# Moving the transpose of the end stage's normalised rows behind the fourth up product

### Which function is being tuned?

```python
h = tok(x)                              # W rows of 4 context tokens, summed, + b: (16, 512, 1024)
a = layernorm(h) @ Win.T + bin          # (16, 512, 128)
for l in range(4):
    y = silu(layernorm(a) * w + b)
    a = a + sconv(y) * sc_lin           # a complex recurrence along the sequence
    y = layernorm(a) * w + b
    y = silu(y @ W1[l].T + b1)          # "up": 128 -> 512
    a = a + y @ W2[l].T + b2            # "down": 512 -> 128
h = h + layernorm(a) @ Wout.T + bout    # "project": 128 -> 1024
h = h + layernorm(h) @ (W + lora).T + bias   # "end": 1024 -> 1024
```

### What was edited?

TensorE's `z_end` in the steps 2 to 7 of a round that has a feed-forward now stands behind `up(3)`; before, it stood behind `up(1)`. No instruction is added or removed, and the other engines' lists are the same.

```diff
                         up(0)
                         up(1)
                         if r.ffn_first(k):
                             z_last()
-                        if r.end(k) and not r.last(k):
-                            z_end()
                         up(2)
                         down(0)
                         if r.end(k) and k == 0:
                             project()
                         up(3)
+                        if r.end(k) and not r.last(k):
+                            z_end()
                         down(1)
                         down(2)
                         down(3).then_inc(f_f2, 1)
```

### Where does the old version spend its time?

The page is one execution under the profiler, slowest core; times in us unless marked ns, Lnnn a source line. Parts: engine busy times, 40 slices in busy tenths (PEclk is TensorE's granted clock), DMA queues, the critical chain, the costliest instruction groups (busy, mean ns, idle before and its releaser), DMA issues.

```text
span 1766.1 us, 21484 instructions
## 1 busy us (share of the span) xinstructions
PE 1550.6 (88%) x7059; PEld 805.8 (46%) x7059; DVE 1342.6 (76%) x3224; ACT 528.6 (30%) x723; POOL 918.8 (52%) x957
## 2 busy tenths in 40 slices
PE   3478867779986899989998999899989998999999
PEld 2344434344443445444544454445544554455444
DVE  7637486858875888888887888788978897877553
ACT  3222323333322333333332333333333332223200
POOL 5724554247773666556664666466656664322100
PEclk8699988899998999999999999999999999999999
DMA  9977996347964567747683777377747773000011
GB/s 225 228 254 217 297 228 129 94 116 146 214 133 99 99 133 141 152 88 141 135 158 69 148 136 158 68 153 143 151 80 136 144 148 72 24 25 25 30 42 48
DMA packets 82421, 230.76 MB, mean 131 GB/s; under 512 B 8572, under 2 KB 19076, under 8 KB 81416
## 3 DMA queue, kind: packets, MB, share of 16 engines
q0 software_dynamic: 39168, 146.82, 46.8%
q1 hardware_dynamic: 41416, 79.45, 12.4%
q10 hardware_dynamic: 1728, 3.15, 0.5%
HBM read 191.63 MB, written 54.55 MB: 139 GB/s over the span
## 4 chain that ended last, share of the span: by engine, by line
DVE 28%; PE 22%; DMA 20%; POOL 15%; issue 10%; ACT 4%; SPq 0%; POOLq 0%; DVEq 0%; ACTq 0%
DMA G<-comb_hi,idx_hi 5%; DVE conv L1325 5%; DMA out<-AR 5%; POOL G L426 4%; PE TF L916 4%; DVE st_e L1157 3%; DVE AR L1299 3%; PE FW L722 3%; POOL rs_c L476 3%; DMA G<-tok_wt,idx_sb 2%; POOL rs_f L476 2%; DMA G<-tok_w 2%; DVE ezT L1312 2%; DMA G<-ptab,idx_sb 2%; DMA G<-comb_lo,idx_sb 2%
## 5 line engine op out<-in xcount | busy, mean ns | idle before, releaser
L899 PE MATMUL FO<-we,ezT 128*128 128x512 f16 x1024 | 394.3, 385 | 0.0
L898 PE MATMUL FO<-we,ezT 128*128 128x512 f16 x1024 | 394.2, 385 | 0.0
L900 PE MATMUL FO<-we,ezT 128*128 128x512 f16 x1024 | 394.2, 385 | 0.0
L916 PE MATMUL TF<-fg,w 128*128 128x512 f32 x512 | 241.9, 595 | 0.0
L625 ACT ACTIVATE conv<-TC,par 128x512 f32<-128x512 f32 x64 | 49.8, 778 | 466.0 <-PE TC L722 466.0
L426 POOL DMA_INDIRECT G<-comb_lo,idx_sb x80 | 138.9, 1736 | 89.9 <-ACT G L554 37.2
L426 POOL DMA_INDIRECT G<-comb_hi,idx_hi x96 | 158.2, 1648 | 48.2 <-issue 26.0
L1325 DVE TENSOR_TENSOR_SCAN conv<-sm,conv 128x512 f32<-128x512 f32 x128 | 175.2, 1409 | 10.4 <-POOL conv L530 10.1
L426 POOL DMA_INDIRECT G<-tok_wt,idx_sb x80 | 132.1, 1651 | 75.0 <-DMA G<-tok_wt,idx_sb 42.4
L679 ACT ACTIVATE fg<-F1a,b1p,sm 128x512 f32<-128x512 f32 x128 | 99.5, 777 | 229.0 <-PE F1a L821 228.6
L1312 DVE SCALAR_TENSOR_TENSOR ezT<-FW,ezT 128x1024 f16<-128x1024 f32 x64 | 78.3, 1224 | 111.0 <-ACT ezT L684 110.7
(11 more groups left out here) (234 smaller groups left out, 2931.6 us busy)
## 6 DMA issues: line engine op xcount, KB each, us to landing
out<-AR SPq DMA_DIRECT2D x58, 256.0 KB, 4.2
out<-oh SPq DMA_DIRECT2D x58, 256.0 KB, 3.1
we<-tok_w SPq DMA_DIRECT2D x8, 1024.0 KB, 16.9
G<-tok_w SPq DMA_DIRECT2D x8, 1024.0 KB, 12.8
comb_hi<-tok_wt SPq DMA_DIRECT2D x6, 1024.0 KB
comb_lo<-tok_wt SPq DMA_DIRECT2D x6, 1024.0 KB
we<-ffn_wt SPq DMA_DIRECT2D x4, 1024.0 KB, 8.4
comb_hi<-tok_wt SPq DMA_DIRECT2D x2, 1028.0 KB
```

Of the source, the lines that this page charges most:

```text
L898: mm(FO[:, o], zh, we[:, v, 0, o], start=v == 0, stop=False)
L899: mm(FO[:, o], zh, we[:, v, 1, o], start=False, stop=False)
L900: last = mm(FO[:, o], zl, we[:, v, 0, o], start=False, stop=v == VC - 1)
L916: return mm(TF[:, :], w2[:, Lf, c, :], fg[:, c, :], start=c == 0, stop=c == FC - 1)
```

### How fast was the old version?

| what | value |
| --- | --- |
| time, median of 3 runs | 1767.44 us (1764.19 to 1767.62) |
| the profiled execution's own time | 1768.32 us |
| its span | 1766.1 us |
| TensorE (PE) busy | 1550.6 us, 88% |
| VectorE (DVE) busy | 1342.6 us, 76% |
| GpSimd (POOL) busy | 918.8 us, 52% |
| ScalarE (ACT) busy | 528.6 us, 30% |
| TensorE from 728 to 892 us, in mid-kernel | 153.32 of 164 us busy, granted clock 0.99 |
| chain of waits, by engine | DVE 28%, PE 22%, DMA 20%, POOL 15%, issue 10%, ACT 4% |

### Faster or slower?

Run time stayed within half a per cent, down by 0.4%.

| | before | after |
| --- | --- | --- |
| time, median of 6 runs | 1765.28 us (1760.41 to 1767.62) | 1757.22 us (1756.18 to 1760.29) |
| ratio of the times, 95% interval | | 0.996 (0.9943 to 0.9977) |
| span of the profiled execution | 1766.1 us | 1754.1 us |

The change makes the kernel 8.1 us faster, 0.46%. In another comparison, on another chip, it took 1759.55 us against 1767.31 us, ratio 0.9953 (0.9938 to 0.9969). The profiled execution of after is its fastest run, so its 12 us of span overstate the gain.

What follows compares the result with a forecast made beforehand. The prediction took TensorE's in-order queue to bound steps 2 to 7: 27 us of waits less 9.7 us for the first SiLU leaves 17 us at best, a little over half kept, some 10 us: 1757 us, 8 in 10 between 1747 and 1766.

Steps and rivals of the forecast that it cites:

- The wait that goes: Steps 2 to 7 of rounds 1 to 7: TensorE's wait for normalised rows before the turn, 27 us over 42 steps.
- hidden in part: TensorE before the turn: a wait like the 7.3 us one is hidden only in part, so not all gain lasts.
- The new wait for the first SiLU: Before the third up product: the turn no longer covers the first SiLU, 0.23 us idle in 42 steps, 9.7 us.
- 0.61 us in front of the turn of an ordinary step: TensorE's idle time before an ordinary step's turn, set against 0.23 us where nothing stands between.
- A little over half of the rest: Of the 17 us left at best over 42 steps, a little over half was counted as gain, some 10 us.
- The waits named for the loss: TensorE then meets other waits earlier: GpSimd's gathers and the feed-forward's rows; rival: they swallow the whole gain, 1777 us, slower 0.10.
- In late steps: Late steps on the chain of waits: the high half follows the turn, up to 2.9 us go, VectorE continues sooner.
- TensorE's queue: Steps 2 to 7 of rounds 1 to 7: it bounds the kernel, nearly always busy and strictly in order.

Runs made afterwards that it cites:

- after with the dense matmuls between: Against the changed kernel, in steps 2 to 7 three dense matmuls moved between the second and third up product: 1751.49 us, again 1747.86 us.

### Why was the prediction right?

The kernel was forecast to take 1757 us, a gain of 10 us, and took 1757.22 us, a gain of 8.1 us (ratio 0.996, 0.9943 to 0.9977). **The main cause of the gain is step 2 of each round**, where the normalised rows of the end stage come late: with three products done ahead of the turn (TensorE's transposes of these rows), step 2 fell from 22.42 to 21.27 us, 6.7 us over rounds 2 to 7. The ordinary steps, 3 to 6, in which the rows come 0.17 us late, gained nothing (20.77 and 20.75 us). Moving the turn in steps 2, 3 and 7 alone gave 1762.07 against 1766.50 us, moving it in steps 4, 5 and 6 alone 1766.86 us. With one product ahead of the turn in place of three, step 2 fell to 21.94 us only, and the time, 1766.68 against 1767.16 us, showed no clear gain.

- *The wait that goes was put at 27 us.* This term was too large. It scaled a total that held a 7.3 us wait of a step 0, whose turn the diff does not touch. Over the whole span TensorE's wait in front of the turn fell from 29.7 to 10.1 us, so 19.6 us went. The 7.3 us wait was not "hidden in part": it is 7.4 us after.
- *The new wait for the first SiLU was put at 0.23 us in 42 steps, 9.7 us.* Right: 42 more of them, 9.3 us. But it was set against 0.61 us in front of the turn of an ordinary step, and that reading was wrong: the 0.61 us stood in a late step 7. The ordinary steps exchanged 0.17 us for 0.22 us.
- *A little over half of the rest was said to stay.* By these counts 19.6 - 9.3 = 10.3 us of TensorE's idle time went, and 8.1 us of time. So 2 us were lost where 7 us were forecast, and the first term had been 7 us too large; that the two errors cancelled is luck. The waits named for the loss hardly grew (TensorE's for the feed-forward's rows from 24.7 to 25.7 us).
- *In late steps ScalarE's fp16 high half of the turned rows was to come up to 2.9 us sooner, and VectorE to go on sooner.* The mechanism was right. In one such step it came 1.4 us sooner (from 4.0 to 2.6 us behind the rows), and VectorE's next sum 1.3 us sooner.
- *TensorE's queue was said to be what bounds the kernel there.* This step was wrong, and the sum survived it. In an ordinary step of the kernel before, a loop through TensorE, ScalarE and VectorE (rows, turn, the products behind it, the last SiLU and the high half, VectorE's sums and scans, next rows) took 20.77 us, while TensorE's own work takes 20.36 us. It showed when three matmuls of the dense product that were ready were put into TensorE's gap with the turn unmoved: the step stayed at 20.77 us and the kernel at 1767.25 us. With the turn moved, the same three matmuls shortened the step to 20.36 us and the kernel to 1751.49 us.
- *Why the ordinary step then gained nothing:* the change takes three products out of that loop, and the step meets TensorE's own list, which now has a gap in front of the third up product, for the first SiLU: 20.75 - 20.36 = 0.39 us, the amount by which three matmuls put into it shortened the step. That this leaves the step within 0.02 us of the old loop is chance. A kernel with one product out of the loop and the three matmuls in the gap bears the account out: 20.37 us and no wait in front of the turn.
- *The earlier high half by itself* gives nothing: written ahead of the fourth SiLU with TensorE's order kept, it left the kernel at 1766.53 us, since VectorE then waited for TensorE's turn of the recurrence behind the same products. What counts is the products' place, between the rows and VectorE's sums or ahead of the rows.
- *The place has a far side too.* With the turn one product further back, behind the second down product, the ordinary step became 20.95 us and the gain was gone (1767.74 us).

What stays open: step 7 fell by 0.6 us as well, but so it did in kernels that were no faster (with the turn moved only in steps 4, 5 and 6, and with only the high half earlier), so nothing shows that the change did it. Step 2 was not moved alone. Where the turn moved in steps 2, 3 and 7 the gain was 4.4 us, not 8, with steps as long as in the changed kernel; the difference is not explained, and the intervals of the two overlap. The rows of step 2 come late behind GpSimd's scale for them (two instructions of 3.2 us together, 0.75 us in an ordinary step); no run changed that.

### What carries over to other kernels?

A short wait that stands in every step of a busy engine is not yet that engine's lost time: it may be the slack of a loop through another engine, and then filling it brings nothing. Test it by adding work that is ready into the wait; if the step keeps its length, the loop is the limit, and only work taken from between the loop's own hand-overs counts, as it did here. After such a cut look for the next limit at once: here a 0.39 us gap stood right behind it, and three ready matmuls in it were worth as much again as the change.

### What did the runs show of the hardware?

TensorE's clock makes the change of round uneven. Windows of TensorE's work right behind its waits in steps 0 and 1; the share behind POOL's count is the granted clock. Before, behind a wait of 2.22 us in step 0 of round 4:

```profile
929.20:932.00 2.80, 2.80 (x8) 1.07 (x9) 2.40 (x5) 0.00 (x0) 0.00 (x0) 0.57 0.24 94
```

and after: the second line behind a wait of 2.21 us in the same step, the first behind the next long wait, of 2.97 us, in step 1:

```profile
942.00:947.00 5.00, 5.00 (x15) 2.13 (x14) 4.04 (x18) 0.60 (x1) 1.21 (x2) 0.50 0.05 10
925.70:928.00 2.30, 2.25 (x10) 1.18 (x11) 2.20 (x5) 0.10 (x1) 0.00 (x0) 1.00 0.29 114
```

Two waits of nearly the same length in the same place, 2.22 and 2.21 us, were followed once by 0.57, mostly the 1.2 GHz level, with matmuls begun every 0.43 us, and once by 1.00, the 2.4 GHz level, every 0.22 us. The Trainium skill says in "TensorE: Matmul & The Clock Gate", section "HAM oscillation — how this bites in real kernels", that a wait can send TensorE back to the lower clock, so that the next work starts slow; the line of before agrees, and the last line of after shows that it need not. In rounds 3 to 7 of three profiles (before, after, after with the dense matmuls between), a step 0 with a granted clock of 1.00 throughout took 23.1 to 24.1 us, and one with such a stretch, 0.93 or 0.94 over the step, 25.0 to 26.3 us. The profile of after has four steps 0 without it and a mean of 23.79 us, that of before two and 24.44 us, that with the dense matmuls between none and 25.64 us; a second profile of the same changed kernel has 24.57 us. This can be one reason why the kernel with the dense matmuls between gained only 7 to 12 us on the changed one, where its steps 2 to 7 are 15 us shorter in the profiles, and why two profiles of one program differ by some us.
